# Turning the merged rows on VectorE in 32x32 blocks, with the layers a step earlier and two ScalarE evictions for each one

**Trace summary.** The page is one execution under the profiler, slowest core; times in us unless marked ns, Lnnn a source line. Parts: engine busy times, 40 slices in busy tenths (PEclk is TensorE's granted clock), DMA queues, the critical chain, the costliest instruction groups (busy, mean ns, idle before and its releaser), DMA issues.

```text
span 409.7 us, 5182 instructions
## 1 busy us (share of the span) xinstructions
PE 401.8 (98%) x1781; PEld 331.4 (81%) x1781; DVE 257.3 (63%) x410; ACT 202.2 (49%) x247; POOL 15.0 (4%) x24
## 2 busy tenths in 40 slices
PE   7999999999999999999999999999999999999994
PEld 5888888888888888888888888888888888888883
DVE  3988776368563876619666296644866368663364
ACT  4875654456444554446443464435654355344122
POOL 1005300000000000000000000000000000000000
PEclk9999999999999999999999999999999999999998
DMA  7998685238543485435844268441864438641000
GB/s 268 392 412 317 213 282 176 104 117 315 160 156 105 164 294 174 154 102 175 288 132 154 95 224 262 154 154 51 289 206 156 142 100 289 201 154 51 2 26 26
DMA packets 23033, 74.12 MB, mean 181 GB/s; under 512 B 2608, under 2 KB 4016, under 8 KB 23024
## 3 DMA queue, kind: packets, MB, share of 16 engines
q1 hardware_dynamic: 21744, 71.51, 51.3%
q0 software_dynamic: 560, 1.84, 1.2%
q10 hardware_dynamic: 720, 0.66, 0.5%
HBM read 71.90 MB, written 2.10 MB: 181 GB/s over the span
## 4 chain that ended last, share of the span: by engine, by line
PE 96%; DMA 2%; DVE 1%; ACTq 0%; ACT 0%; issue 0%; DVEq 0%
PE acc L317 27%; PE acc L316 27%; PE acc L315 27%; PE mlp L343 2%; PE mlp L342 2%; PE mlp L341 2%; DMA x_in<-x 2%; PE merged L343 1%; PE merged L342 1%; PE merged L341 1%; PE turned L356 1%; PE acc L328 1%; PE acc L331 1%; PE acc L335 1%; PE spare L370 0%; ACTq L210 0%
## 5 line engine op out<-in xcount | busy, mean ns | idle before, releaser
L315 PE MATMUL acc<-a_hi,x_hi 128*128 128x512 f32 x496 | 193.6, 390 | 0.0
L317 PE MATMUL acc<-a_lo,x_hi 128*128 128x512 f32 x496 | 193.1, 389 | 0.0
L316 PE MATMUL acc<-a_hi,x_lo 128*128 128x512 f32 x496 | 193.0, 389 | 0.0
L602 DVE TENSOR_TENSOR a_lo<-a_in,a_hi 128x1024 fp32r<-128x1024 f32 x124 | 151.7, 1237 | 57.1 <-ACT a_hi L463 55.6
L463 ACT CAST a_hi<-a_in 128x1024 fp32r<-128x1024 f32 x124 | 128.0, 1049 | 30.6 <-DMA a_in<-adj_t 29.4
L317 PEld LDWEIGHTS acc<-a_lo,x_hi 128*128 128x128 f32 x496 | 93.1, 188 | 19.4
L316 PEld LDWEIGHTS acc<-a_hi,x_lo 128*128 128x128 f32 x496 | 93.1, 188 | 19.2
L315 PEld LDWEIGHTS acc<-a_hi,x_hi 128*128 128x128 f32 x496 | 93.1, 188 | 19.1
L483 ACT ACTIVATE h<-mlp,params_sb 128x512 f32<-128x512 f32 x44 | 30.4, 691 | 87.6 <-PE mlp L343 87.6
L607 DVE CAST h_hi<-h 128x512 fp32r<-128x512 f32 x59 | 25.1, 426 | 59.9 <-ACT h L483 52.9
L611 DVE TENSOR_TENSOR h_lo<-h,h_hi 128x512 fp32r<-128x512 f32 x59 | 40.9, 693 | 2.0
(11 more groups left out here) (78 smaller groups left out, 169.1 us busy)
## 6 DMA issues: line engine op xcount, KB each, us to landing
a_in<-adj_t SPq DMA_DIRECT2D x124, 512.0 KB, 4.0
a_in<-adj_t SPq DMA_DIRECT2D x8, 256.0 KB, 5.8
out<-normed POOLq DMA_DIRECT2D x7, 256.0 KB, 3.9
x_sb<-x SPq DMA_DIRECT2D x6, 256.0 KB, 5.9
x_in<-x SPq DMA_DIRECT2D x6, 256.0 KB, 5.7
w_in<-wts SPq DMA_DIRECT2D x1, 512.0 KB, 6.9
x_sb<-x ACTq DMA_DIRECT2D x2, 128.0 KB, 4.6
x_in<-x ACTq DMA_DIRECT2D x2, 128.0 KB, 5.3
```

The source lines that it names most:

```text
L315: nc.tensor.matmul(acc[b][:, :], xh, ah, start=(t == 0), stop=False)
L316: nc.tensor.matmul(acc[b][:, :], xl, ah, start=False, stop=False)
L317: last = nc.tensor.matmul(acc[b][:, :], xh, al, start=False, stop=(t == T - 1))
L602: nc.vector.tensor_tensor(a_lo[:, s, :], a_in[:, g % LOADS, :], a_hi[:, s, :].bitcast(F32), ALU.subtract).then_inc(a_lo_ready, 1)
```

**Timings so far.**

| What | us |
|---|---|
| Time, median of 3 runs (lowest to highest) | 411.02 (410.94 to 411.33) |
| The profiled execution's own time | 411.39 |
| Its span | 409.7 |
| TensorE matmuls busy | 401.8 (98%) |
| VectorE busy | 257.3 (63%) |
| ScalarE busy | 202.2 (49%) |
| TensorE waiting on other engines, in total | 2.2 (1.4 for the zeros of its first matmuls, 0.8 for the first high part) |
| Low part of a group, VectorE, mean of one | 1.237 |

**Computes.**

```python
def _cxin_conv(x, a, eps, W, b):
    ax = a @ x                              # a: 4096x4096, x: 4096x128
    h = ax + (1.0 + eps[0]) * ax
    for i in range(3):
        h = relu(h @ W[i].T + b[i])         # W[i]: 128x128
    return h
out1 = _cxin_conv(x,  adj, eps1, W1, b1)
out2 = _cxin_conv(x2, adj, eps2, W2, b2)
merged = concatenate((out1, out2), axis=1) @ Wm.T + bm
return layernorm(x + merged)                # over the 128 columns, eps 1e-5
```

**Modification.** The layers of the chunk before run on TensorE from step 1, no longer from step 2, and the merge runs at step 7, no longer at step 9. The four transposes of TensorE are gone. VectorE turns the merged tile in 16 transposes in their place, each of them the four 32x32 blocks of one position in the 128x128 tiles (32 partitions by 128 elements). ScalarE reads each accumulator and each layer result twice, once into the float32r high part and once into float32; before, VectorE made the high part from the float32 copy. In the last chunk the norm of the chunk before is done in the loop over the groups, no longer among the pieces at the end.

```diff
-NORM_STEP = 13
+QUAD = 32
+LAYER_STEP = 1
+MERGE_STEP = LAYER_STEP + 2 * LAYERS
+TAKE_STEP = LAYER_STEP + 4
+TURN_STEP = TAKE_STEP + 2 * LAYERS + 1
...
 # TensorE
-            def turn(m):
-                pe.wait_ge(merged_ready, m + 1)
-                for j in range(TILES):
-                    last = nc.tensor.transpose(turned[:, j * P:(j + 1) * P], merged_sb[:, j * P:(j + 1) * P],
-                                               ident[:, :])
-                last.then_inc(rows_done, 1)
...
-                if 2 <= s < 2 + 2 * LAYERS:
-                    layer((s - 2) % 2, m, (s - 2) // 2)
-                if s == 9:
+                if LAYER_STEP <= s < LAYER_STEP + 2 * LAYERS:
+                    layer((s - LAYER_STEP) % 2, m, (s - LAYER_STEP) // 2)
+                if s == MERGE_STEP:
                     merge(0, m)
                     merge(1, m)
-                if s == 11:
-                    turn(m)
...
 # ScalarE
+                nc.scalar.activation(h_hi[:, b, :], acc[b][:, :], ACT.Copy,
+                                     scale=gain[:, b:b + 1]).then_inc(h_hi_ready[b], 1)
                 nc.scalar.activation(h[:, b, :], acc[b][:, :], ACT.Copy,
                                      scale=gain[:, b:b + 1]).then_inc(h_ready[b], 1)
...
+                nc.scalar.activation(h_hi[:, b, :], mlp[b][:, :], ACT.Relu,
+                                     bias=bias_sb[:, k:k + 1]).then_inc(h_hi_ready[b], 1)
                 nc.scalar.activation(h[:, b, :], mlp[b][:, :], ACT.Relu,
                                      bias=bias_sb[:, k:k + 1]).then_inc(h_ready[b], 1)
...
-                if g == 12:
+                if g == TAKE_STEP + 2 * LAYERS:
                     take_merged(m)
...
 # VectorE
-            def high_h(b, m, n):
-                dve.wait_ge(h_ready[b], count(m, STAGES, n))
-                nc.vector.tensor_copy(h_hi[:, b, :], h[:, b, :]).then_inc(h_hi_ready[b], 1)
...
+            def blocks(tile, quadrant, k):
+                return tile[quadrant * QUAD:(quadrant + 1) * QUAD, :].rearrange(
+                    "p (t k a) -> p t k a", t=TILES, k=P // QUAD)[:, :, k, :]
+
+            def turn(m):
+                dve.wait_ge(merged_ready, m + 1)
+                for d in range(P // QUAD):
+                    for r in range(P // QUAD):
+                        nc.vector.transpose(blocks(turned_sb, r, d), blocks(merged_sb, d, r)).then_inc(turned_ready, 1)
 
             def residual(m):
-                dve.wait_ge(rows_done, m + 1)
-                nc.vector.tensor_tensor(y[:, :], turned[:, :], x1_sb[:, bass.ds(m * COLS, COLS)],
+                dve.wait_ge(turned_ready, (m + 1) * (P // QUAD) ** 2)
+                nc.vector.tensor_tensor(y[:, :], turned_sb[:, :], x1_sb[:, bass.ds(m * COLS, COLS)],
                                         ALU.add).then_inc(y_ready, 1)
...
                 if step == 0:
+                    turn(m)
+                elif step == 1:
                     residual(m)
...
-                if g >= NORM_STEP:
-                    norm_step(m, g - NORM_STEP)
+                if g >= TURN_STEP:
+                    norm_step(m, g - TURN_STEP)
```

More of the change, by code:

```diff
@@ L105, in build @@
         y = sb("y", [P, COLS])
+        turned_sb = sb("turned_sb", [P, COLS])
         normed = sb("normed", [P, COLS])
@@ L174, in build @@
         merged_ready = sem("merged_ready")
-        rows_done = sem("rows_done")
+        turned_ready = sem("turned_ready")
         y_ready = sem("y_ready")
@@ L428, in _ @@
             pe.wait_ge(w_lo_ready, 1)
-            pe.wait_ge(ident_ready, 1)
             pe.wait_ge(resid_lo_ready, 1)
@@ L434, in _ @@
             chunk(LAST, LAST - 1, LAST_LAGS, early_layers)
-            pe.wait_ge(y_ready, LAST)
+            pe.wait_ge(merged_ready, LAST)
             for half in range(2):
@@ L528, in mlp_step @@
             def mlp_step(m, g):
-                if g == 3:
+                if g == TAKE_STEP - 3:
                     take_acc(0, m)
-                if g == 5:
+                if g == TAKE_STEP - 1:
                     take_acc(1, m)
-                if 6 <= g < 6 + 2 * LAYERS:
-                    take_layer((g - 6) % 2, m, (g - 6) // 2)
-                if g == 12:
+                if TAKE_STEP <= g < TAKE_STEP + 2 * LAYERS:
+                    take_layer((g - TAKE_STEP) % 2, m, (g - TAKE_STEP) // 2)
+                if g == TAKE_STEP + 2 * LAYERS:
                     take_merged(m)
-                if g == NORM_STEP + 2:
+                if g == TURN_STEP + 2:
                     deviation(m)
@@ L563, in _ @@
                 a_high(LAST, g)
-                if g < NORM_STEP:
-                    mlp_step(LAST - 1, g)
+                mlp_step(LAST - 1, g)
             take_acc(0, LAST)
             take_layer(0, LAST, 0)
-            deviation(LAST - 1)
             take_layer(0, LAST, 1)
@@ L603, in a_low @@
                                         ALU.subtract).then_inc(a_lo_ready, 1)
-            def high_h(b, m, n):
-                dve.wait_ge(h_ready[b], count(m, STAGES, n))
-                nc.vector.tensor_copy(h_hi[:, b, :], h[:, b, :]).then_inc(h_hi_ready[b], 1)
             def low_h(b, m, n):
                 dve.wait_ge(h_hi_ready[b], count(m, STAGES, n))
+                dve.wait_ge(h_ready[b], count(m, STAGES, n))
                 nc.vector.tensor_tensor(h_lo[:, b, :], h[:, b, :], h_hi[:, b, :].bitcast(F32),
                                         ALU.subtract).then_inc(h_lo_ready[b], 1)
-            def split_h(b, m, n):
-                high_h(b, m, n)
-                low_h(b, m, n)
+            def blocks(tile, quadrant, k):
[6 more added lines that the diff above has]
+                        nc.vector.transpose(blocks(turned_sb, r, d), blocks(merged_sb, d, r)).then_inc(turned_ready, 1)
             def residual(m):
-                dve.wait_ge(rows_done, m + 1)
-                nc.vector.tensor_tensor(y[:, :], turned[:, :], x1_sb[:, bass.ds(m * COLS, COLS)],
+                dve.wait_ge(turned_ready, (m + 1) * (P // QUAD) ** 2)
+                nc.vector.tensor_tensor(y[:, :], turned_sb[:, :], x1_sb[:, bass.ds(m * COLS, COLS)],
                                         ALU.add).then_inc(y_ready, 1)
@@ L687, in norm_step @@
                     dve.wait_ge(stats_ready, (m + 1) * TILES)
-                elif step == 1:
+                elif step == 2:
                     for j in range(TILES):
@@ L698, in mlp_step @@
             def mlp_step(m, g):
[L700 to L705, removed]
-                if g >= NORM_STEP:
-                    norm_step(m, g - NORM_STEP)
+                if g == TAKE_STEP - 3:
+                    low_h(0, m, 0)
+                if g == TAKE_STEP - 1:
+                    low_h(1, m, 0)
+                if TAKE_STEP <= g < TAKE_STEP + 2 * LAYERS:
+                    low_h((g - TAKE_STEP) % 2, m, (g - TAKE_STEP) // 2 + 1)
+                if g >= TURN_STEP:
+                    norm_step(m, g - TURN_STEP)
             first_x_high()
@@ L731, in _ @@
                 a_low(LAST, g)
[L732 to L739, removed]
+                mlp_step(LAST - 1, g)
+            low_h(0, LAST, 0)
+            low_h(0, LAST, 1)
+            low_h(0, LAST, 2)
             take_last_layer()
```

**Predicted.** TensorE was taken to bound the kernel: dropping seven turns of 0.44 us takes away 3.1 us, with the work moved to other engines free and no stall, giving 407.9 us, between 407.2 and 409.4 us.

**Effect.** Run time stayed within half a per cent, down by 0.36%.

| Kernel | median us (lowest to highest) | ratio to the kernel before, 95% interval |
|---|---|---|
| Before, beside the changed kernel | 411.08 (410.82 to 411.52) | |
| Changed | 409.53 (409.39 to 409.86) | 0.9964 [0.9953, 0.9974] |

A forecast was written before the change was run, and what follows sets the result against it.

The forecast's parts named there:

- TensorE bounds the kernel, and seven turns of 0.44 us are worth 3.1 us: On TensorE, which waits for nothing after its first matmuls: removing seven turns of four transposes, 0.44 us each, saves 3.1 us.
- The second eviction on ScalarE is free: On half-idle ScalarE: eight more evictions of 0.69 us a chunk, 5.5 us, cost nothing while TensorE still finds its operands.
- 16 transposes on VectorE take 3.5 to 4.5 us: VectorE's turn of the merged tile: operations on 128 elements follow at 0.22 to 0.28 us, so no stall was expected.
- The limit of 0.40 us each: VectorE's turn before group 13's low part, needed at step 12: 6.5 us are left for 16 transposes, 0.40 us each.
- The tightest place is group 13 at step 12, the same in all seven chunks: VectorE's turn delays group 13's low part: inputs end near 76.2 us, TensorE reaches step 12 near 83.9 us.
- It ends slower if a transpose costs well over 0.40 us: At 0.50 us per VectorE transpose, TensorE stalls 1.6 us in each of seven chunks, about 419 us; chance of slower 0.08.

**Why the prediction missed.**

The main cause: the change does take the transposes' 3.35 us off TensorE, and one stop of TensorE in the last chunk gives 1.71 us of them back. There, before step 14, TensorE waits for the low part of group 15, which VectorE makes too late: its long turn of the chunk before comes first, and then the norm's square root on ScalarE stands in front of that group's high part. With the norm of the chunk before put behind the last low part in that chunk, and nothing else changed, the kernel took 407.71 us where the changed one took 409.53 us and the one before 411.08 to 411.15 us.

- *TensorE bounds the kernel, and seven turns of 0.44 us are worth 3.1 us.* Right, and a little small. With the stop gone, turning on TensorE took 411.30 us and on VectorE 407.71 us; on TensorE's timeline the difference is 3.35 us, 0.48 us a turn. The 0.44 us were read from the chain of work that ended last; in the kernel before, the matmuls behind a turn also start a little late, 21 of them in 4.79 us (85.22 to 90.01 us) where 21 x 0.2267 us are 4.76 us.
- *The second eviction on ScalarE is free.* Right in its outcome. ScalarE's busy time rose from 202.2 to 235.0 us, TensorE waits for no layer, and with the turn on TensorE but these evictions and the earlier layers kept, the time was 411.30 us beside 411.15 us. But the room for it was misread for the last chunk: the forecast puts a branch's next layer 3.4 us and more behind the end of the one before, "in the last chunk too", and there it starts only 2.72 us behind it (389.79 to 392.51 us). Its low part was ready at 392.05 us, 0.46 us before.
- *16 transposes on VectorE take 3.5 to 4.5 us.* Too small: they took 5.30 us in each chunk, 0.33 us from one to the next. The limit of 0.40 us each, worked out for group 13 at step 12, held, and no loop chunk stalls.
- *The tightest place is group 13 at step 12, the same in all seven chunks.* This is the step that failed. The tightest place is group 15 at step 14, with 1.07 us to spare in the first loop chunk where group 13 has 1.32 us, and 1.54 us too late in the last chunk. Two things were passed over there. The diff puts the norm of the chunk before inside the last chunk's loop, where it had been behind it, so that the square root on ScalarE stands between the variance and group 15's high part. And in the last chunk the second branch falls further behind the first from step 12 on, so that steps 12 and 13 hold 6 matmuls each and not 12: TensorE is due at step 14 13.6 us after the merge, where a loop chunk takes 16.3 us. VectorE's low part of group 15 is ready about 15.2 us after the merge in both.
- *It ends slower if a transpose costs well over 0.40 us.* That did not happen, but a smaller form of it did: one stop in one chunk at 0.33 us each. An estimate from the timelines: with a turn of 4.0 us in place of 5.30 us the low part of group 15 would come 1.3 us sooner, and about 0.4 us of the stop of 1.71 us would be left. With the turn as it is and only the square root moved behind group 15's high part, 0.28 us were left of it and the time was 407.92 us. By this run and this estimate, it took both the turn sized too small and the trip over ScalarE left out to make the miss.

**What to carry to other kernels.**

When work moves to an engine with free time, don't price it by that engine's share: follow the operand of the bound engine that stands behind it in the queue, and do so separately for the prologue, the loop and the last pass, which can have other schedules. A small operation that goes over to another engine and back can cost the whole wait of whatever stands behind it there (here moving a square root of 0.30 us took 1.43 us off a stop of 1.71 us); put it behind the work that the bound engine needs next. And read a stop by the distances between starts, not by the idle time alone.

**What the runs showed of the hardware.**

A turn of 32 partitions by 128 elements took VectorE 302 ns (291 to 308 ns), and 16 of them 5.30 us, while one residual addition over 128x512 takes 0.69 us. Each turn holds only a sixteenth of the tile. What an instruction costs apart from its elements can be estimated from another operation of the changed kernel: VectorE's subtraction takes 1240 ns for 1024 elements a partition and 694 ns for 512, so 546 ns go with 512 elements and 148 ns with none; for 128 elements that gives an estimated 148 + 137 = 285 ns. No run here varied the length of a turn itself. The Trainium skill, "VectorE: DVE Perf Modes", section "The TRN2 errata — SBUF-src ops pay a fixed extra latency per instruction", says that many small tiles pay the fixed cost once per tile, and gives a fixed term of about 150 cycles at 0.96 GHz; by it 128 elements would take an estimated (150 + 128) / 0.96 = 290 ns. This trace agrees nearly, with 302 ns.

Four 128x128 transposes on TensorE are shown as 0.27 us each, but in a row they lengthen the run by 0.48 us for all four. And a stop that the wait list gives as 1.44 us cost 1.71 us, because the matmuls that were under way covered its start and the first two behind it started 0.33 and 0.24 us apart and not 0.23 us.
